# A software pipeline over pairs of batches in the cross-attention stage, with the head sum taken off VectorE

## What was changed

The four group functions are replaced by one loop over pairs `n` on each engine, in which the parts of several pairs stand side by side: TensorE forms the scores of pair n+1, the values of pair n-2 and a head sum for pair n; VectorE shifts pair n and inverts the sum of pair n-1. The head sum is now made in two steps: GpSimd adds heads 0 to 3 to heads 4 to 7 (`half_e`), and TensorE adds the four remaining blocks by products with the identity matrix into PSUM, from which VectorE takes the reciprocal. Exponentials have three buffers, `v_wide`, `half_e` and `inv` two, and `ps_o` is split into one half for the values of a pair and one for the head sum. The normalization of a group is written one step of the loop after its moments are taken. In the parts left out, `turn_in`, `project`, `scores` and the copies keep their products and sizes and take the pair or the group as their argument.

```diff
@@ -2375,17 +2377,17 @@
         kT = m.sb("kT", [T, XK, GT])
 
 
-        v_wide = m.sb("v_wide", [T, G, XH, D])
-        e = m.sb("e", [T, PAIRS, XH, N2])
-        top = m.sb("top", [T, PAIRS, N2])
-        total_e = m.sb("total_e", [T, PAIRS, N2])
-        inv = m.sb("inv", [T, PAIRS, N2])
-        attT = m.sb("attT", [D, GT])
+        v_wide = m.sb("v_wide", [T, 2, G, XH, D])
+        e = m.sb("e", [T, E_SLOTS, XH, N2])
+        half_e = m.sb("half_e", [T, 2, XH // 2, N2])
+        top = m.sb("top", [T, 2, N2])
+        inv = m.sb("inv", [T, 2, N2])
+        attT = m.sb("attT", [D, PAIRS, N2])
         total = m.sb("total", [T, G, D])
         after = Norm(m, "after")
         ps_s = m.ps("ps_s", [T, NJ, XK, N2])
         ps_t = m.ps("ps_t", [T, 2, BANK])
-        ps_o = m.ps("ps_o", [T, BANK])
+        ps_o = m.ps("ps_o", [T, 2, N2])
         ps_y = m.ps("ps_y", [T, BANK])
 
         loaded = m.sem("loaded")
@@ -2396,6 +2398,8 @@
         scores_ready = m.sem("scores_ready")
         shifted = m.sem("shifted")
         exp_ready = m.sem("exp_ready")
+        half_ready = m.sem("half_ready")
+        sum_ready = m.sem("sum_ready")
         inv_ready = m.sem("inv_ready")
         att_w_ready = m.sem("att_w_ready")
...
-            def values_in():
+                    fill(i * PER + 2 + o, lambda dst: nc.tensor.matmul(dst, w[:, k * XD:k * XD + T], src[:], start=True, stop=True))
+
+            def values_in(i):
+                if i >= 3:
+                    pe.wait_ge(total_ready, i - 2)
+                pe.wait_ge(taken, i * PER + 2 + ALL_TAKEN)
                 for b in range(G):
                     last = nc.tensor.matmul(ps_y[:, b * D:(b + 1) * D], ctxT[:, b * T:(b + 1) * T], w_v[:],
                                             start=(b == 0), stop=(b == G - 1), skip_group_check=True)
                 last.then_inc(v_filled, 1)
 
...
-            def values(i, pair):
-                pe.wait_ge(att_w_ready, i * PAIRS + pair + 1)
-                for n in range(2):
-                    b = pair * 2 + n
+            def sum_heads(n):
+                pe.wait_ge(half_ready, n + 1)
+                if n > 0:
+                    pe.wait_ge(inv_ready, n)
+                if n >= 2:
+                    pe.wait_ge(att_ready, n - 1)
+                for j in range(XH // 2):
+                    last = nc.tensor.matmul(ps_o[:, 1, :], c.ident[:], half_e[:, n % 2, j, :], start=(j == 0), stop=(j == XH // 2 - 1), skip_group_check=True)
+                last.then_inc(sum_ready, 1)
+
+            def values(n):
+                i, pair = n // PAIRS, n % PAIRS
+                if pair == 0:
+                    pe.wait_ge(v_taken, i + 1)
+                pe.wait_ge(att_w_ready, n + 1)
+                if n > 0:
+                    pe.wait_ge(att_ready, n)
+                pe.wait_ge(inv_ready, min(n + 2, NP))
+                for b in range(2):
                     for at in range(XK):
                         for quad in range(NJ):
                             h = quad * XK + at
                             r = slice(quad * QUAD, (quad + 1) * QUAD)
-                            last = nc.tensor.matmul(ps_o[r, b * T:(b + 1) * T], v_wide[:, b, h, r], e[:, pair, h, n * T:(n + 1) * T],
-                                                    start=(b == 0 and at == 0), stop=(b == G - 1 and at == XK - 1), skip_group_check=True)
-                if pair == PAIRS - 1:
-                    last.then_inc(values_ready, 1)
+                            last = nc.tensor.matmul(ps_o[r, 0, b * T:(b + 1) * T], v_wide[:, i % 2, pair * 2 + b, h, r], e[:, n % E_SLOTS, h, b * T:(b + 1) * T],
+                                                    start=(b == 0 and at == 0), stop=(b == 1 and at == XK - 1), skip_group_check=True)
+                last.then_inc(values_ready, 1)
 
...
+            for n in range(FIRST, LAST + 1):
+                i, even = n // PAIRS, n % PAIRS == 0
+                if pair_at(n + 1):
+                    scores(n + 1)
+                if even and group_at(i - 2):
+                    output(i - 2)
+                if pair_at(n - 2):
+                    values(n - 2)
+                if even and group_at(i + 1):
+                    if i + 1 == 0:
+                        pe.wait_ge(loaded, ALL_LOADED)
+                        pe.wait_ge(padded, 4)
+                    project(i + 1)
+                if not even:
+                    if group_at(i + 1):
+                        values_in(i + 1)
+                    if group_at(i + 2):
+                        turn_in(i + 2)
+                if pair_at(n):
+                    sum_heads(n)
 
...
+            def copy_attention(n):
+                act.wait_ge(values_ready, n + 1)
+                nc.scalar.copy(attT[:, n % PAIRS, :], ps_o[:, 0, :]).then_inc(att_ready, 1)
...
+            for n in range(FIRST, LAST + 1):
+                i, even = n // PAIRS, n % PAIRS == 0
+                if pair_at(n):
+                    exp(n)
+                if pair_at(n - 2):
+                    copy_attention(n - 2)
+                if even and group_at(i + 1):
+                    for o, dst in enumerate((qT[:, 0, :], qT[:, 1, :], kT[:, 0, :], kT[:, 1, :])):
+                        copy_out((i + 1) * PER + 2 + o, dst)
+                if not even:
+                    if group_at(i + 1):
+                        if i + 1 < 2:
+                            act.wait_ge(padded, 4)
+                        copy_values(i + 1)
+                    if group_at(i + 2):
+                        copy_out((i + 2) * PER, xT[:])
+                        copy_out((i + 2) * PER + 1, ctxT[:])
 
...
-            pool.memset(v_wide[:], 0.0).then_inc(padded, 1)
-
-            def group(i, first=False):
-                for pair in range(PAIRS):
-                    pool.wait_ge(inv_ready, i * PAIRS + pair + 1)
-                    nc.gpsimd.tensor_tensor(e[:, pair, :, :], e[:, pair, :, :], repeat(inv[:, pair, :], XH), ALU.mult).then_inc(att_w_ready, 1)
-                if not first:
-                    after.root(nc, pool, c, i - 1)
-
-            group(0, first=True)
-            for i in range(1, NG):
-                group(i)
-            after.root(nc, pool, c, NG - 1)
+            for slot in range(2):
+                pool.memset(v_wide[:, slot, :, :, :], 0.0).then_inc(padded, 1)
+
+            def add_half(n):
+                pool.wait_ge(exp_ready, n + 1)
+                if n >= 2:
+                    pool.wait_ge(sum_ready, n - 1)
+                nc.gpsimd.tensor_tensor(half_e[:, n % 2, :, :], e[:, n % E_SLOTS, 0:XH // 2, :], e[:, n % E_SLOTS, XH // 2:XH, :], ALU.add).then_inc(half_ready, 1)
+
+            def weigh(n):
+                pool.wait_ge(inv_ready, n + 1)
+                nc.gpsimd.tensor_tensor(e[:, n % E_SLOTS, :, :], e[:, n % E_SLOTS, :, :], repeat(inv[:, n % 2, :], XH), ALU.mult).then_inc(att_w_ready, 1)
+
+            for n in range(FIRST, LAST + 1):
+                i, even = n // PAIRS, n % PAIRS == 0
+                if pair_at(n):
+                    add_half(n)
+                if pair_at(n - 1):
+                    weigh(n - 1)
+                if not even and group_at(i - 2):
+                    after.root(nc, pool, c, i - 2)
 
...
-            def pairs(steps, i):
-                for pair in range(PAIRS):
-                    dve.wait_ge(scores_ready, i * PAIRS + pair + 1)
-                    s = ps_s[:].rearrange("p j k n -> p (j k) n")
-                    steps.then(nc.vector.tensor_reduce(top[:, pair, :], s.rearrange("p h n -> p n h"), AX_X, ALU.max))
-                    steps.settle()
-                    nc.vector.tensor_tensor(e[:, pair, :, :], s, repeat(top[:, pair, :], XH), ALU.subtract).then_inc(shifted, 1)
-                    dve.wait_ge(exp_ready, i * PAIRS + pair + 1)
-                    steps.then(nc.vector.tensor_reduce(total_e[:, pair, :], e[:, pair, :, :].rearrange("p h n -> p n h"), AX_X, ALU.add))
-                    steps.settle()
-                    nc.vector.reciprocal(inv[:, pair, :], total_e[:, pair, :]).then_inc(inv_ready, 1)
-
-            def finish(steps, i):
-
+            steps = Steps(dve, dve_steps)
+
+            def shift(n):
+                dve.wait_ge(scores_ready, n + 1)
+                s = ps_s[:].rearrange("p j k n -> p (j k) n")
+                steps.then(nc.vector.tensor_reduce(top[:, n % 2, :], s.rearrange("p h n -> p n h"), AX_X, ALU.max))
+                steps.settle()
+                if n >= E_SLOTS:
+                    dve.wait_ge(values_ready, n - E_SLOTS + 1)
+                nc.vector.tensor_tensor(e[:, n % E_SLOTS, :, :], s, repeat(top[:, n % 2, :], XH), ALU.subtract).then_inc(shifted, 1)
+
+            def invert(n):
+                dve.wait_ge(sum_ready, n + 1)
+                if n >= 2:
+                    dve.wait_ge(att_w_ready, n - 1)
+                nc.vector.reciprocal(inv[:, n % 2, :], ps_o[:, 1, :]).then_inc(inv_ready, 1)
+
+            def add_x(i):
```

(75 more changed lines are left out.)

39 lines of the change are left out of this document (22 added, 17 removed).

## What the kernel has to compute

```python
q = proj_split(Q, W_Q)
k = proj_split(K, W_K)
v = proj_split(V, W_V)
scores = jnp.einsum('bhqd,bhkd->bhqk', q, k) / jnp.sqrt(jnp.float32(dh))
attn = jax.nn.softmax(scores, axis=1)
ctx = jnp.einsum('bhqk,bhkd->bhqd', attn, v)
ctx = ctx.transpose(0, 2, 1, 3).reshape(b, s, d)
return jnp.einsum('bsd,ed->bse', ctx, W_O)
...
x = _layernorm(x + _L1_xattn_ref(x, ctx_1024, ctx_1024, L1_xattn_W_Q, L1_xattn_W_K, L1_xattn_W_V, L1_xattn_W_O), axis=-1)
```

## Where the time went without the edit

| | us |
|---|---|
| median of 3 executions | 2953.52 |
| lowest and highest | 2953.2 and 2958.72 |
| span of the profiled execution | 2948.5 |
| busy in it: PE, DVE, ACT, POOL | 2166.8, 1982.5, 1362.7, 1329.3 |

### Its profile

The page is one execution under the profiler, slowest core; times in us unless marked ns, Lnnn a source line. Parts: engine busy times, 40 slices in busy tenths (PEclk is TensorE's granted clock), DMA queues, the critical chain, the costliest instruction groups (busy, mean ns, idle before and its releaser), DMA issues. The chain is left out here.

```text
span 2948.5 us, 48792 instructions
## 1 busy us (share of the span) xinstructions
PE 2166.8 (73%) x19339; PEld 1324.6 (45%) x19339; DVE 1982.5 (67%) x3225; ACT 1362.7 (46%) x1991; POOL 1329.3 (45%) x1015
## 2 busy tenths in 40 slices
PE   3888656765377589989949999999999974554703
PEld 1455445544145455555525555545545542433303
DVE  4564446887445355655527989888889885887576
ACT  1444315553255422222237666666675651221387
POOL 3332234555332000000019898898988984333001
PEclk7899778897588799999979999999999998666756
DMA  4331010000333200000022222222222220000000
GB/s 102 84 83 42 9 35 16 17 16 3 93 83 93 62 1 1 1 1 1 9 63 84 73 77 78 79 76 73 84 75 67 81 79 26 22 15 1 9 0 29
DMA packets 135840, 135.75 MB, mean 46 GB/s; under 512 B 22576, under 2 KB 128832, under 8 KB 132416
## 3 DMA queue, kind: packets, MB, share of 16 engines
q1 hardware_dynamic: 128064, 131.07, 15.4%
q10 hardware_dynamic: 7552, 1.58, 0.3%
HBM read 109.73 MB, written 16.58 MB: 43 GB/s over the span
## 5 line engine op out<-in xcount | busy, mean ns | idle before, releaser
L2250 POOL TENSOR_TENSOR mam_h<-mam_h,mam_c_all 128x1024 f32<-128x1024 f32 x256 | 658.7, 2591 | 88.5 <-DVE mam_h L2322 88.5
L2322 DVE TENSOR_TENSOR_SCAN mam_h<-mam_decay,mam_ps_b 128x1024 f32<-128x1024 f32 x256 | 574.5, 2274 | 96.9 <-PE mam_ps_b L1953 94.7
L1953 PEld LDWEIGHTS mam_ps_b<-mam_diag,mam_duT 64*128 64x128 f32 x4096 | 251.1, 190 | 219.4 <-DVE mam_h L2322 128.9
L2144 ACT ACTIVATE mam_decay<-mam_delta,mam_a_neg 128x508 f32<-128x508 f32 x512 | 331.3, 709 | 32.9 <-DVE mam_h L2322 28.6
L1953 PE MATMUL mam_ps_b<-mam_diag,mam_duT 64*128 64x128 f32 x4096 | 296.8, 287 | 55.4 <-DVE mam_h L2322 43.6
L760 DVE TENSOR_REDUCE at_top<-at_ps_s 128x8 f32<-128x1024 f32 x128 | 156.7, 1224 | 201.2 <-PE at_ps_s L485 201.0
L1972 PE MATMUL mam_ps_y<-mam_h,all_ident 64*64 64x512 f32 x2048 | 255.3, 614 | 14.2 <-POOL mam_h L2250 14.2
L1490 ACT ACTIVATE moe_silu<-moe_ps_g 128x512 f32<-128x512 f32 x144 | 86.0, 597 | 289.6 <-PE moe_ps_g L1437 263.5
L624 ACT ACTIVATE at_e<-at_ps_e 128x1024 f32<-128x1024 f32 x128 | 131.1, 1025 | 116.3 <-PE at_ps_e L485 111.9
L1440 PE MATMUL moe_ps_u<-moe_ynT,moe_w_up 128*128 128x512 f32 x288 | 158.8, 635 | 35.2 <-DVE moe_hidden L1626 35.2
L1437 PE MATMUL moe_ps_g<-moe_ynT,moe_w_gate 128*128 128x512 f32 x288 | 156.5, 627 | 0.8 <-ACT moe_ynT L1482 0.8
(11 more groups left out here) (356 smaller groups left out, 4502.0 us busy)
## 6 DMA issues: line engine op xcount, KB each, us to landing
mam_c_all<-mam_c_rows SPq DMA_DIRECT2D x256, 256.0 KB, 3.4
at_rows<-at_split SPq DMA_DIRECT2D x64, 192.0 KB, 2.9
at_q<-at_rows SPq DMA_DIRECT2D x32, 192.0 KB
at_k<-at_rows SPq DMA_DIRECT2D x32, 192.0 KB
at_q<-at_rows SPq DMA_DIRECT2D x32, 128.0 KB
at_k<-at_rows SPq DMA_DIRECT2D x32, 128.0 KB
all_x_all<-in_x SPq DMA_DIRECT2D x8, 256.0 KB, 4.8
at_q<-at_rows SPq DMA_DIRECT2D x32, 64.0 KB
```

Of the source, the lines that this page charges most:

```text
L1953: last = nc.tensor.matmul(ps_b[:, slot, odd, :, at // 2, x:x + HT], duT[r, d, s % DT, at, :], diag[r, chunk % SLOTS, at, :, :], start=True ...
L2144: last = nc.scalar.activation(decay[:, s % SLOTS, :, n, :, 1:T], src, ACT.Exp, scale=a_neg[:, d, s % DT, st:st + 1])
L2250: nc.gpsimd.tensor_tensor(flat(h[:, slot, :, :, :, :]), flat(h[:, slot, :, :, :, :]), flat(c_all[:, chunk, :, :, :, :]), ALU.mult).then_in ...
L2322: nc.vector.tensor_tensor_scan(row(h[:, s % H_SLOTS, :, :, :, :]), row(decay[:, s % SLOTS, :, :, :, :]), row(ps_b[:, s % 2, :, :, :, :]), ...
```

## Forecast, written ahead of the run

VectorE with waits on GpSimd, and TensorE in turn, were to bound a cross-attention group at 21.5 us instead of 30.8: 9.3 us saved in seven groups, 65 us, so 2953.5 - 65 = 2888 us, range 2866 to 2910 us.

## Measured

Faster: a run takes 2.3% less time than it did.

| | before | after |
|---|---|---|
| median of the executions | 2953.36 us | 2882.02 us (2879.43 to 2886.27) |
| ratio, 95% interval | | 0.9767 (0.9753 to 0.9781) |
| span of the profiled execution | 2948.5 us | 2878.6 us |
| length of the cross-attention stage in it | 264.4 us | 198.2 us |

The stage is taken from the first fill of `v_wide` with zeros to the first instruction of the next stage (2463.2 to 2727.6 us before, 2460.9 to 2659.1 us after). 66.2 of the 69.9 us between the two spans lie in it (these are differences of times with one decimal, good to 0.1 us). So its length is a finer measure than the whole time, and both are given. A second set of 5 executions of the kernel after gave 2884.7 us, 0.9783 (0.9767 to 0.9799), and a stage of 197.8 us.

A forecast was written before the change was run, and what follows sets the result against it.

The forecast's parts named there:

- The base of the new period: Cross-attention group: VectorE's 25.3 us less the head sum's 7.3 us (3.65 us a pair) leaves 18.0 us.
- The holds: Cross-attention group: the 128x4 VectorE operation and four normalized-result writes sometimes wait for a whole GpSimd operation, 2 to 5 us more.
- the 21.5 us of the forecast: Cross-attention: a group should take 20 to 23 us, say 21.5, where it took 30.8 us.
- A saving of 9.3 us in each of seven groups, 65 us: Cross-attention: 9.3 us saved a group, seven groups counted because the last group's tail stays a bare chain: 65 us.
- TensorE was to get about 3 us a group more: Cross-attention: eight 256-column products a group add about 3 us, some 20.5 us at clock 0.67; may trail VectorE in even step.
- limited by VectorE with such waits and by TensorE in turn: Cross-attention: what limits the new group of 20 to 23 us, VectorE with its waits on GpSimd alternating with TensorE.
- GpSimd's addition: Cross-attention: an addition half the multiplication's size, 2.3 us estimated from its 4.5 us, making GpSimd 14.6 us a group.
- The strongest way to the other side: Cross-attention: five small VectorE operations each wait 4.5 us, 38 us a group, 3004 us; chance of slower 0.04.

## Afterwards

### Why the prediction was right

The forecast was 2888 us (2866 to 2910 us); the kernel took 2882.02 us.

The main cause, as the runs show it: VectorE carries most of the cross-attention stage, so overlapping its work with the other engines' pays only if some of that work leaves it, and the head sum was the part that could. Each half needs the other. With the pipeline alone, the sum still a VectorE reduction of 3.65 us a pair, the kernel took 2927.89 us (0.9918 of before) with VectorE busy for 118.57 of 120 us. With the sum alone moved to GpSimd and TensorE, in the old order, it took 2979.0 us (1.0087): VectorE then stood waiting 118.5 us for the sum it no longer made. Together they took 0.9767, and the stage fell from 264.4 to 198.2 us.

Point by point:

- The base of the new period was to be VectorE's work less the head sum, 25.3 - 7.3 = 18.0 us a group. That held: in one group of the kernel after VectorE is busy for 22.20 of 22.60 us, and from 2535 to 2626 us its only wait of more than 0.15 us is one of 0.7 us. What fills it beyond 18.0 us are holds, the next point.
- The holds, small VectorE operations that wait for a busier GpSimd, were to cost 2 to 5 us a group more. The mechanism was right and the size in the range, but the five operations of a group shared it otherwise than it says. The four writes of the normalized result took 7.05 to 7.41 us in four groups where they had taken 1.11 us, 6.2 us more. The variance operation on 128x4 elements, which the 18.0 us count with its old 2.60 us, took 0.73 us there, 1.9 us less. So 18.0 + 6.2 - 1.9 = 22.3 us, and a group takes 22.6 us, not the 21.5 us of the forecast. Put ahead of the reciprocal, where GpSimd is idle, the 32 writes of the stage fell from 44.0 us to the 8.9 us of the kernel before, so the hold is GpSimd's doing.
- A saving of 9.3 us in each of seven groups, 65 us, was two errors that cancelled by luck: the saving was 8.2 us a group, over in effect eight groups (66.2 us of stage), since the first six pairs, with no group to finish yet, follow each other every 6.9 us and the later ones every 11.3 us or more. The rest, 69.9 - 66.2 = 3.7 us of the spans, lies in other stages, whose starts scatter by more than that.
- TensorE was to get about 3 us a group more, 20.5 us in all at the clock of before, and perhaps to run behind in the even step. The addition was too low by a quarter: 32.5 us for 8 groups is 4.1 us. The total was too high: 17.78 us in the group of 22.60 us, at a granted clock of 0.85 where it had been 0.67. TensorE is not the fullest engine, but its order is a second limit of nearly the same length. With the writes moved out of GpSimd's way and nothing else, the kernel took 2889.02 us (0.9784), a stage of 198.4 us, for VectorE then waited 3.04 us a group for the head sum, at the end of TensorE's step, and its variance operation was held for up to 3.85 us. The forecast's "limited by VectorE with such waits and by TensorE in turn" was nearer to this than VectorE's row alone.
- GpSimd's addition was put at 2.3 us and measured 2.36 us.
- The strongest way to the other side, all five small operations held for a whole multiplication each and a time of 3004 us, did not come about. The holds that did were under a third of it (6.2 + 0.6 us against 22.5 us a group).

The three buffers of exponentials were not tested downwards: with two, by the program's order, VectorE's subtraction of a pair would wait for a values product that TensorE issues only behind scores which wait for that subtraction, so the loops would stand still. Upwards, a fourth beside the moved writes changed the stage by 1.0 us, from 198.4 to 197.4 us.

The Trainium skill has a rule on this in "SBUF — State Buffer", section "Who interferes with whom": VectorE's `tensor_scalar` can run in a mode that takes a second pair of ports which is also GpSimd's only one, for the whole instruction, so that one of the two blocks; a reduction, or an operation with at most one SBUF input outside such a mode, does not. The trace agrees on both sides: `tensor_scalar` on 128x128 elements took 4.55 us beside a multiplication of 4.51 us, while the four moment operations, with one SBUF input each, took 0.87 us together beside GpSimd's addition (2567.76 us), as they had beside its multiplication in the kernel before (2620.70 us). In which mode the writes ran no trace shows.

### What to carry to other kernels

Overlap and offload are worth little apart where the chain and the engine's load are of like length: moving work off an engine that then waits for its result made the kernel slower (1.0087), overlapping an engine that is already busy for 25.3 of 31 us gave 0.8%, with 4.2 us a group lost to a new hold, and both together gave 2.3%. When a hold or a wait is taken away, ask at once what stands 1 us behind it: three single moves here gained nothing (the writes ahead of the reciprocal, the head sum sooner, the whole head sum on TensorE), and only filling the wait for the sum with the addition and moments, together with taking the 2.4 us addition off GpSimd, brought the stage from 198.2 to 180.4 us and the kernel from 2882.02 to 2866.94 us. And place VectorE's small `tensor_scalar` operations where GpSimd is idle: one on 128x4 elements took 0.17 us free and up to 3.85 us beside a multiplication.

### What the runs showed of the hardware that was not expected

- The stage became shorter with more work on TensorE, but the added work and its clock do not explain it by themselves. With eight identity products a pair, not four, and the filled wait, TensorE was busy for 74.7 of 80 us from 2540 to 2620 us at a granted clock of 1.00 (2.4 GHz), and in the kernel after for 59.9 us at 0.83. There, scores behind about 5 us without work took 2.09 us at a clock of 0.50 (1.2 GHz) and those in the next step 1.17 us at 1.00. But the same added products in the order of the kernel after also gave a clock of 0.92 in that stretch, with a stage of 205.5 us, and the filled wait without them gave 0.91, the scores at 1.17 us each time in that stretch, and 193.0 us. The 12.6 us between the versions with and without GpSimd's addition go with writes that were held for 4.2 us a group less; how much of them is the clock's was not taken apart.
- A VectorE operation that waits behind GpSimd gets its turn between two GpSimd instructions that follow each other, one operation each time here. In the kernel after the variance operation, begun at 2569.20 us under an addition of 2567.54 to 2569.90 us, took 0.73 us, though a multiplication came right behind, from 2569.86 to 2574.40 us. Of the four writes from 2576.23 us the first was done before the addition began; the second got its turn as the addition ended, the third was held over the whole multiplication, and the fourth was free:

```profile
2576.39 2.51 DVE L170 TENSOR_SCALAR all_x_all<-xat_total,xat_after_moments,xat_after_rstd 128x128 f32<-128x128 f32 x1
2578.83 4.55 DVE L170 TENSOR_SCALAR all_x_all<-xat_total,xat_after_moments,xat_after_rstd 128x128 f32<-128x128 f32 x1
2583.30 0.34 DVE L170 TENSOR_SCALAR all_x_all<-xat_total,xat_after_moments,xat_after_rstd 128x128 f32<-128x128 f32 x1
```
